# LN1 of the coming batch: from two VectorE passes to ScalarE and GpSimd, among the projection chunks

## The edit

For the batches after the first, ScalarE now writes xn = x * rstd - mean * rstd (an activation with a scale and a bias per partition), GpSimd multiplies xn by the scale row in place and then adds the shift row into hm_a. GpSimd also forms the two small tiles nmean1 and shift1 behind the inverse deviation. The ScalarE activations come after the rounding of chunks 5 to 8; the GpSimd pairs come after the RoPE sums of chunks 8 to 12. The eight VectorE operations of each later batch go; batch 0's own LN1 stays on VectorE. The wait in `residual` moves on by a batch.

```diff
--- before.py
+++ after.py
@@ -122,6 +122,8 @@
         vare = sb("vare", [128, TT], fp32, p1)
         nmean = sb("nmean", [128, TT], fp32, p1)
         shift = sb("shift", [128, TT], fp32, p1)
+        nmean1 = sb("nmean1", [128, TT], fp32, p1)
+        shift1 = sb("shift1", [128, TT], fp32, p1)
         cst = sb("cst", [128, 2, TT], fp32, p1)
         negm = sb("negm", [128, GRP, TT], fp32, p1)
         rsum = sb("rsum", [128, GRP, TT], fp32, p1)
@@ -210,6 +212,7 @@
         weights_hi_set, weights_lo_set = sem("weights_hi_set"), sem("weights_lo_set")
         c_exp, silu_step = sem("c_exp"), sem("silu_step")
         mod_product, mod_step = sem("mod_product"), sem("mod_step")
+        ln1_negated, ln1_shift_set, ln1_normed = sem("ln1_negated"), sem("ln1_shift_set"), sem("ln1_normed")
         mod_stored, rows_a_loaded = sem("mod_stored"), sem("rows_a_loaded")
         rows_b_loaded = sem("rows_b_loaded")
         stats_taken, mean_var = sem("stats_taken"), sem("mean_var")
@@ -559,6 +562,25 @@
                 pool.wait_ge(rstd_set, ln2_s(b) + 1)
                 nc.gpsimd.tensor_tensor(shift[:, :], nmean[:, :], rstd[:, :], ALU.mult).then_inc(shift_set, 1)
 
+            def mean_shift_first(b):
+
+                nc.gpsimd.tensor_scalar(nmean1[:, :], mv[:, :, 0], -1.0, 1.0, ALU.mult, ALU.mult).then_inc(ln1_negated, 1)
+                pool.wait_ge(ln1_negated, b)
+                pool.wait_ge(rstd_set, ln1_s(b) + 1)
+                nc.gpsimd.tensor_tensor(shift1[:, :], nmean1[:, :], rstd[:, :], ALU.mult).then_inc(ln1_shift_set, 1)
+
+            def scale_first(b, i):
+
+                pool.wait_ge(ln1_normed, (b - 1) * TT + i + 1)
+                pool.wait_ge(rows_a_loaded, b * 16 + 16)
+                nc.gpsimd.tensor_tensor(xn[:, i, :], xn[:, i, :], rows_a[:, 1, :], ALU.mult).then_inc(ln1_scaled, 1)
+
+            def add_first(b, i):
+
+                pool.wait_ge(ln1_scaled, b * TT + i + 1)
+                pool.wait_ge(rows_transposed, ln1_n(b - 1) * 2 + 2)
+                nc.gpsimd.tensor_tensor(hm_a[:, i, :], xn[:, i, :], rows_a[:, 0, :], ALU.add).then_inc(ln1_done, 1)
+
             def x_add(b, m):
 
                 pool.wait_ge(out_gated, b + 1)
@@ -622,6 +644,12 @@
                         scatter(n - 3)
                     if n == 4 and b + 1 < B:
                         inverse_std(ln1_s(b + 1))
+                        mean_shift_first(b + 1)
+                    if b + 1 < B:
+                        if 0 < n - 8 <= TT:
+                            add_first(b + 1, n - 9)
+                        if 0 <= n - 8 < TT:
+                            scale_first(b + 1, n - 8)
                     if n == 12:
                         normalise(b, 0)
                     if n == 15:
@@ -782,6 +810,15 @@
                 nc.scalar.activation(xn[:, i, :], xs[:, b * TT + i, :], ACT.Identity, bias=shift[:, i:i + 1],
                                      scale=rstd[:, i:i + 1]).then_inc(xn_set, 1)
 
+            def normalise_first(b, i):
+
+                act.wait_ge(rstd_set, ln1_s(b) + 1)
+                act.wait_ge(ln1_shift_set, b)
+                if b > 2:
+                    act.wait_ge(ln2_scaled, (b - 2) * TT)
+                nc.scalar.activation(xn[:, i, :], xs[:, b * TT + i, :], ACT.Identity, bias=shift1[:, i:i + 1],
+                                     scale=rstd[:, i:i + 1]).then_inc(ln1_normed, 1)
+
             def router_exps(b):
                 act.wait_ge(route_step, b * ROUTE + 2)
                 for i in range(TT):
@@ -792,6 +829,8 @@
 
                 for n in range(NQK - 2):
                     rot_hi(b, n)
+                    if b + 1 < B and 0 <= n - 5 < TT:
+                        normalise_first(b + 1, n - 5)
                     if n + 2 in V_AT:
                         values_hi(b, V_AT[n + 2])
                     if n + 2 in S_AT:
@@ -1065,8 +1104,7 @@
 
                 dve.wait_ge(head_projected, b * NH + NH)
                 dve.wait_ge(rows_b_loaded, b * 16 + 16)
-                if b > 0:
-                    dve.wait_ge(ln1_done, min(b + 2, B) * TT)
+                dve.wait_ge(ln1_done, min(b + 3, B) * TT)
                 nc.vector.scalar_tensor_tensor(xn[:, :, :], ps[:, O_BANK:O_BANK + 2, :].rearrange("p c (t d) -> p (c t) d", d=D),
                                                1.0 / WSCALE, rows_b[:, 0:1, :].to_broadcast([128, TT, D]),
                                                ALU.mult, ALU.mult).then_inc(out_gated, 1)
@@ -1092,10 +1130,6 @@
                             if b == 1:
                                 dve.wait_ge(x_loaded, 16)
                             statistics(ln1_s(b + 1), (b + 1) * TT)
-                        if n in LN1_FIRST:
-                            modulate_first(b + 1, LN1_FIRST[n])
-                        if n in LN1_REST:
-                            modulate_first_rest(b + 1, LN1_REST[n])
                     if n in S_AT:
                         maxima(b, S_AT[n])
                     if n - 1 in S_AT:
```

## The computation

```python
mod = (_silu(c) @ wmod).reshape(8, 6, 1, -1)
sa, ca, ga, sb, cb, gb = (mod[:, k] for k in range(6))
...
h = _layernorm(x) * (1 + ca) + sa                 # LN1
x = x + ga * attention(h)                         # 16 heads, 4 KV heads, RoPE, causal softmax, Wo
h = _layernorm(x) * (1 + cb) + sb                 # LN2
x = x + gb * (routed_experts(h, top 2 of 15) + shared_expert(h))
```

## Where the time went without the edit

| what | value |
|---|---|
| time, median of 3 runs (lowest to highest) | 1422.81 us (1422.07 to 1423.18) |
| profiled execution: time, span | 1422.92 us, 1421.3 us |
| granted TensorE clock, mean | 0.968 |
| TensorE (PE) busy | 1298.6 us, 91% |
| VectorE (DVE) busy | 1271.4 us, 89% |
| ScalarE (ACT) busy | 809.3 us, 57% |
| GpSimd (POOL) busy | 877.1 us, 62% |
| PE by 40 slices, tenths | 6679999999999999999999999999998788999970 |

### One profiled run, no edit

How to read it: one execution, slowest core, us unless ns; L and a number is a source line. 1 busy time by engine, 2 the same in 40 slices (tenths; PEclk the granted TensorE clock), 3 DMA queues, 4 the chain that set the end, 5 groups by cost and what they waited for, 6 DMA issues and landing times. The chain is left out here.

```text
span 1421.3 us, 29490 instructions
## 1 busy us (share of the span) xinstructions
PE 1298.6 (91%) x9791; PEld 906.9 (64%) x9791; DVE 1271.4 (89%) x2891; ACT 809.3 (57%) x2233; POOL 877.1 (62%) x1100
## 2 busy tenths in 40 slices
PE   6679999999999999999999999999998788999970
PEld 2246766766676667667666766676666676688860
DVE  6989899999999989998999999997888679899978
ACT  2259537843882497358537844883498365444430
POOL 2465458657955774787478657955774727655550
PEclk8899999999999999999999999999999899999995
DMA  6422231123103310421141123104302534344429
GB/s 229 126 66 85 50 75 38 35 72 93 50 1 99 80 35 9 120 53 35 38 105 38 35 67 98 41 2 105 75 27 103 164 122 141 111 128 126 127 64 345
DMA packets 79824, 121.32 MB, mean 85 GB/s; under 512 B 11848, under 2 KB 49867, under 8 KB 78813
## 3 DMA queue, kind: packets, MB, share of 16 engines
q1 hardware_dynamic: 67772, 96.18, 24.8%
q0 software_dynamic: 7680, 19.06, 4.0%
q10 hardware_dynamic: 4224, 4.19, 0.8%
HBM read 49.96 MB, written 29.57 MB: 56 GB/s over the span
## 5 line engine op out<-in xcount | busy, mean ns | idle before, releaser
L595 POOL TENSOR_TENSOR pr<-pr,rinv 128x512 f32<-128x512 f32 (+3 forms) x512 | 362.6, 739 | 157.9 <-DVE rinv L1050 157.3
L585 POOL TENSOR_TENSOR rot<-rot,rt 128x512 f32<-128x512 f32 x160 | 207.9, 1305 | 210.3 <-DMA rt<-rot 209.4
L760 ACT ACTIVATE pr<-ps,negm 128x512 f32<-128x512 f32 (+3 forms) x512 | 266.5, 537 | 99.6 <-DVE negm L1045 96.9
L1045 DVE TENSOR_REDUCE negm<-ps 128x1 f32<-128x512 f32 (+3 forms) x512 | 221.2, 477 | 21.7 <-PE ps L1544 20.9
L746 ACT CAST qk_hi<-rot 128x512 f16<-128x512 f32 x160 | 99.2, 620 | 231.6 <-POOL rot L585 231.5
L1056 DVE SCALAR_TENSOR_TENSOR pt_lo<-ps,pt_hi 128x512 f16<-128x512 f32 (+1 forms) x384 | 215.3, 589 | 4.1 <-ACT pt_hi L770 4.1
L1027 DVE TENSOR_TENSOR rot<-ps,ropes 128x1024 f32<-128x1024 f32 x160 | 194.5, 1220 | 26.4 <-PE ps L1452 20.0
L770 ACT ACTIVATE pt_hi<-ps 128x512 f16<-128x512 f32 (+1 forms) x384 | 188.4, 533 | 18.3 <-PE ps L1563 14.4
L1563 PE MATMUL ps<-ident,pr 128*128 128x128 f32 x1280 | 172.8, 277 | 18.0 <-DVE pt_lo L1056 16.1
L1563 PEld LDWEIGHTS ps<-ident,pr 128*128 128x128 f32 x1280 | 140.3, 142 | 35.4 <-DVE pt_lo L1056 19.1
L1450 PE MATMUL ps<-qk_hi 128*128 128x512 f16 (+3 forms) x512 | 153.6, 300 | 7.1 <-ACT pr L760 7.1
(11 more groups left out here) (212 smaller groups left out, 3053.9 us busy)
## 6 DMA issues: line engine op xcount, KB each, us to landing
rt<-rot SPq DMA_DIRECT2D x320, 128.0 KB, 2.3
xt<-expert_in SPq DMA_DIRECT2D x80, 130.0 KB, 2.1
yk<-results SPq DMA_DIRECT2D x16, 512.0 KB, 8.8
stage<-w_t SPq DMA_DIRECT2D x4, 1408.0 KB, 6.1
expert_in<-hm_b SPq DMA_DIRECT2D x8, 512.0 KB, 5.3
xt<-expert_in SPq DMA_DIRECT2D x32, 128.0 KB, 3.1
out<-yk ACTq DMA_DIRECT2D x8, 512.0 KB, 7.0
rows_b<-mod_rows SPq DMA_DIRECT2D x8, 384.0 KB, 3.9
```

Source lines behind the costliest of these rows:

```text
L585: nc.gpsimd.tensor_tensor(rt1[:, r, :], rt1[:, r, :], rt2[:, r, :], ALU.subtract).then_inc(qk_rotated, 1)
L595: last = nc.gpsimd.tensor_tensor(p, p, rinv[:, slot, i:i + 1].to_broadcast([128, w]), ALU.mult)
L760: nc.scalar.activation(pr[:, slot, P_AT[i]:P_AT[i] + w], ps[:, bank, col:col + w], ACT.Exp, bias=negm[:, slot, i:i + 1], accum_out=rsum[:, ...
L1045: nc.vector.tensor_reduce(negm[:, slot, i:i + 1], ps[:, bank, col:col + 128 * (i + 1)], AX.X, ALU.max, negate=True).then_inc(max_ready, 1)
```

## Forecast, written ahead of the run

VectorE was taken to bound batch 0's projection, TensorE the later batches' except at the change of stage. Gains of 4 and 4.8 us less 1 us make about 8 us less: 1415.0 us, range 1409.0 to 1422.0.

## Measured

The edit cost 0.54% of the run time.

The changed kernel takes 1430.11 us (median of 4 runs, 1426.82 to 1433.06) against 1422.44 us for the kernel before (1421.11 to 1423.18, 4 runs). The ratio is 1.0054, 95% interval 1.0042 to 1.0066: about 7.7 us slower. The profiled execution is the lowest of the four, 1426.82 us with a span of 1425.2 us (before 1421.3), so the trace shows 3.9 us of the loss, and the other executions may have lost more in the same places.

What follows compares the result with a forecast made beforehand.

Steps and rivals of the forecast that it cites:

- Batch 0 gives back 4 us: Batch 0's projection, where VectorE sets the pace: an estimated 4 us of the 5.2 us freed from VectorE is gained.
- Later batches are bound by TensorE, and gain 0.8 us each at the change of stage: Six later batches: TensorE hides most VectorE savings; only passes late in the stage count, 0.8 us each, 4.8 in all.
- GpSimd has room, 7.42 of 10 us busy: Batch 4's projection: GpSimd, busy 7.42 of 10 us, has room for the added passes, 5.8 us a batch.
- Stretched VectorE passes take back about 1 us in all: VectorE's SBUF passes stretch beside GpSimd's; eight more GpSimd passes a batch cost about 1 us in all.
- The rival: GpSimd delays RoPE sums and stretches VectorE's passes; six later batches lose 1 us each, batch 0 gains nothing: 1429; slower 0.12.

## Review

### Why the prediction was wrong

**The main cause of the outcome.** VectorE's pass qk_lo forms the fp16 remainder of each projection chunk from two SBUF tiles, in 0.65 us when nothing holds it. GpSimd's eight added passes a batch fill the idle time between its RoPE sums and its softmax normalisation, and late in the stage a qk_lo pass is then held while GpSimd goes through several instructions. In the kernel before the longest qk_lo pass took 2.20 us; in the changed kernel four took 3.48, 5.38, 4.69 and 3.48 us, and each ended 0.56 us or less after GpSimd's unbroken run. One wait of GpSimd for its own previous pass, between an addition and the next scaling, with nothing else altered, brought the full change from 1.0054 to 0.9962 of the kernel before (1430.1 to 1416.2 us), with no pass over 2.33 us. Leaving the same wait out of a kernel with GpSimd passes of the same length and reads, which was at 0.9962 too, brought that one to 1.0055, and passes of up to 5.38 us came back. With that wait the change is a gain of 5 us; without it, a loss of 8.

**Batch 0 gives back 4 us.** Right in kind and near in size: its attention output is gated at 214.0 us instead of 219.2, 5.2 us earlier, and TensorE is busy 9.77 of 10 us in its projection where it was 8.52. With the new path for batch 1's LN1 alone, which is made in batch 0's projection, the kernel took 2.6 us less. The granted clock was also higher at 65 to 75 us, 1.00 in place of 0.91; how much of the 5.2 us is the clock's was not separated.

**Later batches are bound by TensorE, and gain 0.8 us each at the change of stage.** The first half was right, the second too large: with GpSimd's passes taken out altogether the six batches took 797.75 us against 799.74, a gain of 0.3 us each.

**GpSimd has room, 7.42 of 10 us busy.** This was the reading that misled. It had the room as a sum, and kernels with passes or fills of the same length and a small gap between them took 1416 to 1417 us. But the busy share does not tell a good placement from a bad one: late in batch 4's projection GpSimd is busy 9.54 of 10 us in the changed kernel and 9.65 in the one with the wait, which is 13 us faster.

**Stretched VectorE passes take back about 1 us in all.** This step failed. The prediction named the mechanism (one pass of 476 ns in the median had taken 2289 ns) but gave it 1 us, with no working, and did not look at the qk_lo passes. The term measured 13.1 us, the distance between the change (1.0054) and the change with the added wait (0.9962). In the trace, instead of 0.8 us less each of the six later batches took 1.6 us more (9.4 us in all). The qk_lo passes grew by 29.0 us (146.1 to 175.1 us over 160), but that sum is not the price: with gaps around one place of the stage alone their mean was still 1086 ns, against 1095, and the kernel was at 0.9992. Most of what costs is the long hold late in a stage. A pass held 5.38 us made the next RoPE product late, then the half swap by DMA behind it, so that GpSimd stood idle 4.79 us, and its RoPE sums and normalisations were late at the change of stage, where TensorE waited 1.42 and 1.78 us instead of 0.79. Gaps around that one place gave back 8.8 of 13.1 us.

**The rival was closer in its time, for half of its reason.** It had 1429 us by GpSimd's queue delaying the RoPE sums and by longer VectorE passes, with no gain in batch 0. The longer passes were there. But the first gating did come 5.2 us earlier, and the delay of the queue by itself costs nothing: fills of 0.74 us at the places of the 0.73 us passes, with a gap in each pair, took 1417.25 us.

**Which passes are held.** The page "SBUF — State Buffer" of the Trainium skill, section "Who interferes with whom", states that a VectorE instruction with two SBUF inputs contends with a GpSimd instruction that reads SBUF, and that one with at most one SBUF input does not. The traces agree: qk_lo was held, and the RoPE product out of PSUM stayed at 1220 ns. By the same page of the Trainium skill, section "SBUF: two separate sides", whichever of the two starts first keeps the shared ports for the whole instruction. Here the pass of 5.38 us was passed over at the ends of five GpSimd instructions (the four of the normalisation and one RoPE sum) and went only behind the sixth, so in this kernel a held pass can wait for far more than the one instruction that it meets.

**What stays open.** A run without a gap is not enough for a hold. Such runs of 15.5 us (615.12 to 630.58) stand in the kernel before, and one of 24.1 us in the kernel with the added wait, and the qk_lo passes inside them took 1.42 us at most; during the very normalisation where the changed kernel's pass was held 5.38 us, the kernel with the wait let it through in 1.00 us. Nor does every gap help: with GpSimd's passes two chunks earlier there was one of 0.16 us 2.75 us ahead of a pass that was then held 3.71 us, and the kernel was at 1.0076. By what rule the next instruction is chosen no trace here shows, and so neither why a gap several instructions earlier suffices, nor whether it acts as a gap or by shifting GpSimd's passes a little against VectorE's. Whether passes that only write would be harmless without gaps was not run, as the fills had the added wait too. About 4 of the 13.1 us lie outside the gaps around the normalisation; which passes they belong to was not separated.

### What to carry to other kernels

Before moving work to GpSimd, find VectorE's passes with two SBUF inputs in the trace, and after the move compare their longest durations, not their mean, with those before; GpSimd's busy share does not tell the two cases apart. If one is held over several GpSimd instructions, try a wait of GpSimd for its own last pass shortly before that place, and read the longest pass again: here such a wait cost nothing that could be measured and was worth 13 us. And judge a hold by where it lies in the pipeline and how long it is, not by the sum of the passes.

### What the runs showed of the hardware

A VectorE pass of 0.65 us with two SBUF inputs took up to 5.38 us beside GpSimd, over six GpSimd instructions, and ended 0.56 us after the last of them; with GpSimd's passes two chunks earlier three were held 3.7 us and ended while GpSimd worked on. A gap of 0.17 us between two GpSimd passes, 2.8 us before the normalisation during which the pass had been held, and likewise one of 0.08 us directly in front of it (604.55 + 0.72 to 605.35), went with a pass of 1.00 and 1.09 us there. Two VectorE passes with one SBUF input or none, the RoPE product and the row maximum, kept their durations beside the same GpSimd work: 1220 ns for the product, and 477 and 478 ns for the maximum.
